# Two expert layers re-paced, and a cast and a negation of linear attention moved between engines

**Profiler page.** How to read it: one execution, slowest core, us unless ns; L and a number is a source line. 1 busy time by engine, 2 the same in 40 slices (tenths; PEclk the granted TensorE clock), 3 DMA queues, 4 the chain that set the end, 5 groups by cost and what they waited for, 6 DMA issues and landing times.

```text
span 1363.8 us, 36087 instructions
## 1 busy us (share of the span) xinstructions
PE 1136.5 (83%) x10747; PEld 863.6 (63%) x10747; DVE 1035.8 (76%) x2745; ACT 891.0 (65%) x2091; POOL 811.1 (59%) x1161
## 2 busy tenths in 40 slices
PE   2877777777777888878996978999999998786997
PEld 2444444444444555447996866777777776686996
DVE  1999999999999989886674756778788675463664
ACT  2999999999968989865553443554545444343553
POOL 6444545454536666302777546788877887457775
PEclk8899999999979999789998998999989898798998
DMA  4998743334434324614767555334334343254663
GB/s 100 230 224 242 173 69 69 69 69 69 70 48 88 81 64 87 134 38 156 233 223 218 170 150 145 111 111 121 113 105 113 111 113 97 91 185 160 215 222 123
DMA packets 183511, 177.58 MB, mean 130 GB/s; under 512 B 24940, under 2 KB 150153, under 8 KB 182993
## 3 DMA queue, kind: packets, MB, share of 16 engines
q1 hardware_dynamic: 151680, 116.37, 35.5%
q10 hardware_dynamic: 22608, 41.29, 8.7%
q0 software_dynamic: 9088, 18.25, 4.5%
HBM read 79.69 MB, written 56.84 MB: 100 GB/s over the span
## 4 chain that ended last, share of the span: by engine, by line
PE 42%; issue 14%; POOL 13%; ACT 12%; DVE 10%; DMA 3%; SPq 2%; DVEq 1%; ACTq 1%; POOLq 0%
PE bank L1140 10%; PE bank L1150 9%; ACT a_ex L884 6%; POOL xdisp L291 3%; ACT a_neg L877 3%; DVE a_qphi L966 3%; PE bank L702 3%; PE bank L1552 2%; PE bank L740 2%; PE bank L1653 2%; POOL r_fac L1486 2%; PE bank L1132 1%; PE bank L1604 1%; DVE a_kphi L966 1%; PE bank L1628 1%
## 5 line engine op out<-in xcount | busy, mean ns | idle before, releaser
L884 ACT ACTIVATE a_ex<-a_neg 128x512 f32<-128x512 f32 x512 | 306.2, 629 | 2.2 <-DVE a_neg L952 2.1
L1189 ACT ACTIVATE f_hT<-bank,wc 128x128 f32<-128x128 f32 x624 | 177.8, 368 | 166.0 <-PE bank L1140 144.7
L877 ACT ACTIVATE a_neg<-bank 128x512 f32<-128x512 f32 x288 | 172.8, 600 | 55.3 <-PE bank L702 42.4
L602 POOL TENSOR_TENSOR a_rest<-a_qk,a_parts 128x512 f32<-128x512 f32 x32 | 37.2, 1161 | 239.3 <-ACT a_parts L853 239.3
L1140 PE MATMUL bank<-f_xT,wc 128*128 128x128 f32 x1248 | 172.5, 283 | 7.1 <-DMA wc<-w1b 2.2
L966 DVE SCALAR_TENSOR_TENSOR a_kphi<-bank,a_ex 128x512 f32<-128x512 f32 x256 | 169.1, 681 | 8.2 <-ACT a_ex L884 5.5
L966 DVE SCALAR_TENSOR_TENSOR a_qphi<-bank,a_ex 128x512 f32<-128x512 f32 x256 | 171.3, 680 | 2.0 <-ACT a_ex L884 1.9
L291 POOL DMA_INDIRECT xdisp<-row,posi x128 | 126.1, 985 | 78.0 <-DVE posi L375 42.3
L1150 PE MATMUL bank<-w2s,f_hT 128*128 x1248 | 171.7, 281 | 0.7 <-issue 0.4
L952 DVE TENSOR_SCALAR a_neg<-bank 128x512 f32<-128x512 f32 x224 | 153.0, 683 | 25.0 <-PE bank L702 20.3
L702 PE MATMUL bank<-a_pstk,a_stk 96*128 96x256 bf16 x512 | 100.7, 292 | 81.1 <-DVE a_qphi L966 48.5
(11 more groups left out here) (210 smaller groups left out, 2610.4 us busy)
## 6 DMA issues: line engine op xcount, KB each, us to landing
wc<-w1b ACTq DMA_DIRECT2D x156, 258.0 KB
a_stk<-a_bounce SPq DMA_DIRECT2D x192, 128.0 KB, 4.6
r_stk<-r_bounce SPq DMA_DIRECT2D x384, 64.0 KB
a_bounce<-a_parts SPq DMA_DIRECT2D x32, 384.0 KB, 2.3
r_bounce<-r_parts SPq DMA_DIRECT2D x96, 128.0 KB, 2.3
xdisp<-zrow SPq DMA_DIRECT2D x26, 429.0 KB, 7.9
xb<-xdisp SPq DMA_DIRECT2D x156, 71.5 KB
row<-xres SPq DMA_DIRECT2D x8, 568.0 KB, 4.9
```

The source lines that it names most:

```text
L877: nc.scalar.activation(neg[:, s % 4, :], RING[s % 4][:], ACT.Relu, scale=-1.0).then_inc(neg_act, 1)
L884: nc.scalar.activation(ex[:, s % 4, :], neg[:, s % 4, :], ACT.Exp, scale=-1.0 if s % 2 == 0 or s == 9 else 1.0).then_inc(expd, 1)
L1189: nc.scalar.activation(hT[:, j % HB, k * P:(k + 1) * P], h_bank[j % 2][:, k * P:(k + 1) * P], ACT.Gelu, bias=wc[:, j % WB, HID + k:HID + k ...
```

**Timings so far.**

- time, 3 runs: 1364.23 to 1372.37 us, median 1368.19
- the profiled execution: 1365.57 us, its span 1363.8 us
- busy over the span: TensorE 83%, VectorE 76%, ScalarE 65%, GpSimd 59%
- 200 to 300 us (attention): VectorE 97.09, ScalarE 95.56, TensorE 79.67, GpSimd 46.38 us busy, granted clock 1.00
- the attention copy of line 872, once a round: starts at 180.79 and 197.89 us
- a negation of VectorE (line 952) and the operation after it: start at 180.25 and 180.84 us
- VectorE's longest wait for a block (xb), 600 to 845 us: 10.9 us
- VectorE's longest wait for a block (xb), 1130 to 1364 us: 12.3 us
- GpSimd's block stores, back to back: start every 1.29 us
- mean granted clock over the span: 0.943

**Task.**

```python
# linear attention: 16 heads of 8, 128 features each
q_p = jax.nn.elu(jnp.einsum('bhnd,hdf->bhnf', q, proj)) + 1.0
k_p = jax.nn.elu(jnp.einsum('bhnd,hdf->bhnf', k, proj)) + 1.0
kv = jnp.einsum('bhnf,bhnd->bhfd', k_p, v)
attn = jnp.einsum('bhnf,bhfd->bhnd', q_p, kv) * z[..., None]
...
# experts: 8 of them, hidden size 512, one chosen for each row
indices_s, scores = jnp.argmax(gates, axis=1), jnp.max(gates, axis=1)
for e in range(E):
    mask = (indices_s == e).astype(x.dtype)[:, None]
    h = jax.nn.gelu(x @ w1[e] + b1[e], approximate=False)
    out = out + mask * (h @ w2[e] + b2[e])
out = out * scores[:, None]
```

**Patch.** In attention the high part of the split is cast on GpSimd from the copy of queries and keys, and no longer on ScalarE from PSUM; ScalarE makes ten of sixteen negative parts where it made nine, and VectorE six where it made seven. In the first expert layer the stores' semaphores are cut after 10, 20 and 39 blocks where they were cut after 20 and 39; SyncE waits for the first 39 stores, and loads rows back, with 15 to 12 blocks left where it did with 25 to 19; the other early steps of the retention layer move as shown, and the second batch's middle part goes behind the blocks. In the second expert layer the routing of the second part is done in blocks 2 to 6 where it was in blocks 3 to 9. The last five hunks, from `early` on, are the retention layer's on SyncE, GpSimd, TensorE, ScalarE and VectorE, in this order.

```diff
         route1 = Route(nc, buf, moe, route_sems, 1, 24)
-        back = dict(rows=xres, cuts=(20, 39), out=[sem(f"rows_out{i}") for i in range(3)], loaded=[sem(f"rows_in{i}") for i in range(3)])
+        back = dict(rows=xres, cuts=(10, 20, 39), out=[sem(f"rows_out{i}") for i in range(4)], loaded=[sem(f"rows_in{i}") for i in range(3)])
         final = dict(rows=out.rearrange("p t d -> (p t) d"), cuts=(31,), out=[sem(f"final_out{i}") for i in range(2)])
...
     ROUTE_AT = 18
+    ON_ACT, ON_DVE = (0, 2, 4, 5, 6, 8, 9, 10, 12, 14), (1, 3, 7, 11, 13, 15)
     LINEAR = AT_BANK[:, 0:HC * E]
...
     ln = Norm(nc, buf, sem, "a", sums_on_pool=True)
+    hi_done = S("hi")
     ld, init, v_zero, p_split, p_stored, p_zero, p_stacked = (S(n) for n in (
...
             def rest_of(b):
-                pool.wait_ge(qk_sb, 2 * b + 2)
+                pool.wait_ge(qk_sb, b + 1)
+                if b > 0:
+                    pool.wait_ge(stored[1 - b % 2], 16 * ((b + 1) // 2))
+                nc.gpsimd.tensor_scalar(parts[:, 0], qk[:], 1.0, 0.0, ALU.mult, ALU.add).then_inc(hi_done, 1)
+                pool.wait_ge(hi_done, b + 1)
                 nc.gpsimd.tensor_tensor(rest[:], qk[:], parts[:, 0], ALU.subtract).then_inc(rest_done, 1)
...
                 if not known(b) or b >= 1:
-                    pe.wait_ge(qk_sb, 2 * b)
+                    pe.wait_ge(qk_sb, b)
                 if not known(b) or b >= 4:
...
                 pe.wait_ge(an_done, 2 * b + 2)
-                pe.wait_ge(qk_sb, 2 * (b + 4) if holds(b, 3) else 2 * NB)
+                pe.wait_ge(qk_sb, b + 4 if holds(b, 3) else NB)
                 for t in range(TPB):
...
-            def high(b, p):
-                if not known(b) or b > 0:
-                    act.wait_ge(stored[1 - p], 8 * (b + p))
-                nc.scalar.copy(parts[:, 0], MISC[:].rearrange("p (s n) -> p s n", s=2)).then_inc(qk_sb, 1)
-
             def copy_v(b, p):
...
             def exponential(b, s):
-                if s % 2 == 0 or s == 9:
-                    act.wait_ge(neg_act, (U // 2 + 1) * b + s // 2 + (2 if s >= 9 else 1))
+                if s in ON_ACT:
+                    act.wait_ge(neg_act, len(ON_ACT) * b + ON_ACT.index(s) + 1)
                 else:
-                    act.wait_ge(neg_dve, (U // 2 - 1) * b + s // 2 + (0 if s > 9 else 1))
+                    act.wait_ge(neg_dve, len(ON_DVE) * b + ON_DVE.index(s) + 1)
                 nc.scalar.activation(ex[:, s % 4, :], neg[:, s % 4, :], ACT.Exp,
-                                     scale=-1.0 if s % 2 == 0 or s == 9 else 1.0).then_inc(expd, 1)
+                                     scale=-1.0 if s in ON_ACT else 1.0).then_inc(expd, 1)
...
                 for s in range(U):
-                    if s % 2 == 0 or s == 9:
+                    if s in ON_ACT:
                         negative(b, s)
...
                         copy_qk(b + 2, p)
-                    if s == 5 and holds(b, 2):
-                        high(b + 2, p)
                     if s == 7 and before:
...
                 copy_qk(b, b)
-                high(b, b)
                 copy_v(b, b)
...
                 for s in range(U):
-                    if s % 2 and s != 9:
+                    if s in ON_DVE:
                         negative(b, s)
...
     eb = moe["eb"]
+    STEPS = (3, 4, 5, 6, 7, 9) if const else (2, 3, 3, 3, 4, 6)
     cuts = back["cuts"]
...
                     rows_transpose(j + 1)
-                if j == BASE + 5:
+                if j == BASE + STEPS[2]:
                     route.counts(pe, 1, TOTALS, RANKS)
...
                 gelu(j)
-                if j == BASE + 3:
+                if j == BASE + STEPS[0]:
                     route.exponentials(act, 1)
...
         def routing(i):
-            if i == 3:
+            if i == STEPS[0]:
                 route.logits(dve, 1)
                 route.choose(dve, 1)
-            if i == 4:
+            if i == STEPS[1]:
                 route.scores(dve, 1)
-            if i == 5:
+            if i == STEPS[2]:
                 route.take_counts(dve, 1, TOTALS, RANKS)
-            if i == 6:
+            if i == STEPS[3]:
                 route.running(dve, 1)
-            if i == 7:
+            if i == STEPS[4]:
                 route.places(dve, 1)
-            if i == 9:
+            if i == STEPS[5]:
                 route.block_map(dve, 1)
...
         def early(left):
-            if left == 25:
+            if left == 15:
                 rows_home(sp, before, back, 0)
-            if left in (25, 23, 21, 19):
-                g = (25 - left) // 2
-                load_rows(sp, buf, back, g, min(g, 1))
+            if 12 <= left <= 15:
+                load_rows(sp, buf, back, 15 - left, min(15 - left, 1))
...
         def early(left):
-            if left == 28:
+            if left == 32:
                 row_root(0)
-            if left == 15:
+            if left == 16:
                 rest_of(0)
                 weigh(0, 0)
-            if left == 13:
+            if left == 14:
                 low(0)
-            if left == 7:
+            if left == 5:
                 rest_of(1)
                 weigh(1, 1)
-            if left == 5:
+            if left == 1:
                 low(1)
...
         def early(left):
-            if left == 18:
+            if left == 15:
                 pe.wait_ge(flow["const"], 16 * len(const))
                 norm_transposes(0, 0)
-            if left == 16:
+            if left == 13:
                 project(0, 0, 0)
-            if left == 14:
+            if left == 11:
                 project(0, 0, 1)
-            if left == 13:
+            if left == 9:
                 norm_transposes(1, 1)
-            if left == 11:
+            if left == 8:
                 project(1, 1, 0)
-            if left == 9:
+            if left == 5:
                 project(1, 1, 1)
-            if left == 6:
+            if left == 4:
                 norm_transposes(2, 0)
...
         def early(left):
-            if left == 18:
+            if left == 15:
                 copy_xnT(0, 0)
-            if left == 13:
+            if left == 9:
+                high(0, 0)
                 copy_xnT(1, 1)
-            if left == 12:
-                high(0, 0)
-            if left == 10:
+            if left == 8:
                 middle(0)
-            if left == 4:
+            if left == 3:
                 high(1, 1)
-            if left == 2:
-                middle(1)
...
         def main(begin):
+            middle(1)
             copy_v(0, 0)
...
         def early(left):
-            if left == 21:
+            if left == 17:
                 dve.wait_ge(bulk["zero"][1], 16 * ZCHUNKS)
                 normalised(0)
-            if left == 17:
+            if left == 14:
                 normalised(1)
-            if left == 16:
+            if left == 13:
                 turn(0, 0)
-            if left == 14:
+            if left == 11:
                 turn(0, 1)
...
                 running_sum(0)
-            if left == 12:
+            if left == 8:
                 normalised(2)
-            if left == 11:
+            if left == 7:
                 turn(1, 0)
-            if left == 9:
+            if left == 5:
                 turn(1, 1)
...
```

**Outcome.** The edit saved 0.86% of the run time.

| | before | after |
|---|---|---|
| median, 20 runs each | 1368.86 us | 1357.83 us |
| range | 1360.89 to 1375.09 | 1346.99 to 1363.17 |
| the profiled execution / its span | 1365.57 / 1363.8 us | 1358.45 / 1356.6 us |
| busy: TensorE, VectorE, ScalarE, GpSimd | 83, 76, 65, 59% | 84, 75, 66, 61% |
| mean granted clock | 0.943 | 0.952 |

The ratio is 0.9914, 95% interval 0.9897 to 0.9931: 11.8 us less by the ratio (11.0 by the two medians), between 9 and 14, where 27 were forecast.

A forecast was written before the change was run, and what follows sets the result against it. Vector was taken to bound attention, waits behind row stores and scatter the expert layers. Savings of 13 + 9 + 5 = 27 us from 1368.2 gave 1341 us, range 1328 to 1357.

The forecast's parts named there:

- the second term: First expert layer: SyncE's wait behind the first 39 blocks' row stores, moved ten blocks later, no longer stalls: 9 us.
- the first: Attention: vector sets the pace; one negation less there saves 0.4 to 0.5 us per round, 13 us over 32 rounds.
- The third term: Second expert layer: routing three blocks nearer the start lets the last 40 tiles' scatter start 5 to 6 us earlier: 5 us.
- The 78 stores fill GpSimd to the end: Second expert layer: after the scatter, which keeps GpSimd until 1253 us, the stores occupy it until the kernel ends.
- the strongest way to the other side: GpSimd's waits in the first expert layer delay retention 20 us, scalar's negations take attention's gain: 1375 us; slower, chance 0.04.
- The other half of that mechanism: Attention: scalar's three negations in a row take the gain there; part of the 1375 us case; slower, chance 0.04.

**Why the prediction was right in one of its three terms.**

The change brought 11.8 us (ratio 0.9914, 0.9897 to 0.9931), where 27 were forecast: 1341 us, 1328 to 1357. The measured 1357.83 us lies just above that range.

**The main cause of the gain is the stall that is gone from the first expert layer.** This is the second term, that SyncE stands behind the row stores and the stall goes when the wait comes later, and it was right. SyncE waited with 25 blocks left for the stores of the first 39 and issued no block load meanwhile; VectorE stood 10.9 us for a block. With the wait ten blocks later it is already met. From the first to the last row store the six profiled kernels with this part took 113.9 to 116.2 us, the two without it 122.8 and 122.5. That is 7.7 us on average, where 9 us were forecast. Added alone it made the kernel 4.7 us faster (ratio 0.9966, 0.994 to 0.9992). With everything but this part the ratio was 0.9992 (0.9962 to 1.0022): without it no gain is left that can be told from nothing, and as the last part added it is worth 10.7 us. Its share of the 11.8 us so lies between 4.7 and 10.7 us. The rest, up to 7.1 us and give or take 4, appears only when the other parts stand on top of it, and no trace shows in which stage; it stays open.

**The step that failed is the first: "In attention the vector engine sets the pace", worth 13 us; measured, nothing.** It read the bound from busy time: VectorE 97.1 and ScalarE 95.6 of 100 us, so with one negation of 0.6 us less on VectorE the round should fall from 17.1 to 16.6 us. The round stayed at 17.10 us. VectorE's idle time became a wait for an exponential that now stands behind negation 5 on ScalarE, 0.9 us a round. With the negation given back and only the cast taken from ScalarE, ScalarE had 0.5 us less work a round, waited 0.5 us longer for TensorE, and the round was 17.10 us. With negation 13 moved in place of negation 5 it was 17.10 us as well. With that negation given back and negations 9 and 13 swapped, so with the same number of operations on each engine, it was 17.36 us. What sets the round, as the chain of waits of the kernel before reads, is a loop that goes around the engines through the ring of four banks: ScalarE from negation 6 to the copy of kvT, TensorE's transposes, VectorE, TensorE's feature tiles and again ScalarE. Both engines are nearly full, but the cast and negation 5 stood beside this loop, and at its new place negation 5 lies on a second one that is as long (VectorE reaches its copy of kvS at 218.41 us, the transposes for it end at 218.38). The last swap was meant to take an operation off the first loop and shorten the round by 0.5 us; a longer one took over, over VectorE's sum 9 and TensorE's output projection. That the round hangs on the hand-overs is shown by equal numbers of operations with unequal rounds. That this loop is the one that sets 17.10 us is read from the trace and not shown by a shorter round; whether some placement reaches 16.6 us stays open.

The Trainium skill, in Perfetto Trace Analysis, Identifying the Most-Contended Engine, says to find the engine with the highest occupancy and optimise that one first. By that rule VectorE was the right engine. This case's traces disagree: its busy share fell from 97.2 to 93.4% and the time did not move. The Trainium skill, on the same page under Optimization Strategy, says to look at the gaps on the chosen engine and at what will update the awaited semaphore. On VectorE there was hardly such a gap in the kernel before (0.2 us in 180 us); the waits that belong to the loop were ScalarE's for TensorE, 0.7 us a round.

The straight-line rounds of attention after the loop took 262.6 us before and 258.0 after, but 262.0 and 262.8 in two other kernels with the same changed attention. No gain of attention can be claimed.

**The third term, 5 us for the earlier routing, failed too, in its first step.** It said that with the routing three blocks nearer the start the scatter of the last 40 tiles would start 5 to 6 us earlier. Counted from the layer's first result product it started at 18.9 to 20.1 us with early routing (five kernels) and at 21.7 to 21.9 with late (three): 2.2 us earlier. The stall at block 31, the first that waits for those tiles (from the start of the result product before it to the start of the next), fell from 12.0 to 15.7 us to 7.1 to 9.8 us, but mostly because TensorE came to it later: the 31 blocks ahead of it took 65.7 to 70.7 us, where they took 62.6 to 66.5. The stall is 5.8 us shorter, the way to it 4.4 us longer. It was overlooked that the routing steps (logits and choice, then scores, counts and running sums) stand in VectorE's queue ahead of what TensorE needs next. The granted clock over 63 us of these blocks was lower too: 0.95 to 0.97 with late routing, with early 0.95 in the two kernels that took 65.7 and 66.8 us and 0.88 to 0.89 in the other three. In the changed kernel even the 1.9 us that its scatter started earlier after the end of the retention layer were lost: the last tile's transfer took 4.2 us, where it took 2.3. "The 78 stores fill GpSimd to the end" held for the kernel before until 10 us from the end (a store every 1.29 us from 1254 to 1345 us, 101.8 us for all). In the changed kernel the stores took 109.3 us and GpSimd's waits for VectorE's finished rows rose from 5.2 to 12.7 us, so there TensorE's products set the end. GpSimd began its output stores 14.9 us earlier and issued the last 7.4 us earlier.

TensorE's timeline of after shows the price of the packing (start, us, instruction, idle before):

```profile
1169.43 0.27 PE L1131 MATMUL bank<-ident,f_xn 128*128 128x128 f32 x1
1173.50 1.44 PE L304 MATMUL bank<-oh,ones 128*128 128x320 f32 x2 [3.80 <-DVE oh L332]
1174.73 1.27 PE L305 MATMUL bank<-oh,U 128*128 128x320 f32 x2
...
1179.95 1.06 PE L1149 MATMUL bank<-w2s,f_hT 128*128 x8
1184.64 0.33 PE L1131 MATMUL bank<-ident,f_xn 128*128 128x128 f32 x1 [3.63 <-DVE f_xn L1231]
```

Two waits of 3.8 and 3.6 us come from VectorE, while it chooses and sums for the routing; in the kernel before none there was longer than 2.5 us.

The mechanism named as the strongest way to the other side, GpSimd waiting for rows loaded back later, did occur, at 6.1 us, and cost nothing that the end shows: it caught up, and at 783.60 us waited for VectorE's rows again. The other half of that mechanism, ScalarE's three negations in a row, is VectorE's new wait of 0.9 us a round; but with negation 5 given back the wait went and the round stayed, so it is not what kept the gain away.

**What to carry to other kernels.**

Two engines at 97 and 96% busy do not show that load sets the round: before an operation is moved, walk the chain of waits once around, and check that the operation lies on it and that no second chain of the same length passes its new place. A queue engine that blocks on a late event while it also feeds the pipeline is the cheap thing to look for: moving that wait ten blocks later was worth 4.7 us alone and 10.7 us with the rest, of 11.8. When work is brought forward into a queue to unblock a later stage, count what it holds up at its new place, and judge it by when the later stage is reached and not by how short the wait there became.

**What the runs showed of the hardware.**

After a pause of TensorE its next pieces are slow. In the profile after, the eight products of a block took 1.71 us at 1245.14, 1246.85 and 1248.77 us, behind a pause of 4.3 us, and 0.89 us when it had run for some time. The granted clock of 1232 to 1247 us was 0.88 (a mean over slow and fast products), that of 1168 to 1187 us, with the two waits shown above, 0.77; 1207 to 1232 us had 1.00. The Trainium skill, TensorE: Matmul & The Clock Gate, What's actually happening, gives 1.2 GHz as the clock of the idle or cold engine and 2.4 GHz as that of the busy one; by that rule, as an estimate, products right behind a pause take twice their time, and the trace agrees (1.71 against 0.89 us). A stall so costs more than its own length: three groups at 1.71 us are 2.5 us more. The kernel before, behind a pause of 11.8 us, had one group at 1.71 us and one at 1.22, 1.2 us more, so of these two the longer pause had the smaller extra.

In the loop nearly all rounds repeat within 0.01 us, in seven kernels at 17.10 us and in one at 17.36; most straight-line rounds of the same attention take 18.0 to 19.4 us. They also carry routing, scatter and mixing work, and what of the difference is theirs was not tried.

The same code of the second expert layer took 181.9 to 191.7 us in five traces. The longest is the changed kernel's: from the stall to the last store it took 102.0 us, where the kernel before took 96.5. Of this 5.5 us, gaps of TensorE without a releaser make 2.4 us (six, 10.5 to 12.3 us apart, from 1273 to 1333 us; waits from 1246 to 1349 us: total, times, longest); in the kernel before there is one of 0.4 us behind its stall:

```profile
PE bank L1139 <- issue: 2.4, 6, 0.5
```

What makes them, and why they are there in one execution and not in another, stays open.
